# Per-pixel warp of 4 images on one core: where two pairs' item lists stand in the second first pass

## The chip, the cores and the metric

One core of a Trainium2 chip. The metric is the device time of one execution in microseconds (us), here the median of 3 runs. Engines: TensorE (PE, with its weight loads PEld), VectorE (DVE), ScalarE (ACT), GpSimd (POOL), and SyncE (SP), which issues most of the DMAs.

## What is computed

The input `x` is 4 images of 64 channels, 400 by 400 pixels, float32. Each pixel gets a centre and a step (two numbers each) from 1x1 convolutions, and from these a target pixel. Sources are scattered to their targets, the last writer wins, and the image is sampled bilinearly where each target was sent:

```python
offset = center * relu(step)
th = minimum(round(gh + offset[..., 0]), h - 1)
tw = minimum(round(gw + offset[..., 1]), w - 1)
tgt = mod(int(th * w + tw), h * w)
sample = grid_flat.at[tgt].set(grid_flat)
sampled = grid_sample_bilinear(feature, normalised(sample))
proped = sampled * prob + feature * (1 - prob)
out = feature * prob + proped * (1 - prob)
```

where `prob` is the sigmoid of a third 1x1 convolution.

## The kernel before

**Stages.** Two images are worked on together as a pair (64 channels each on 128 partitions), so there are 2 pairs. A tile is 8 image rows of a pair (1600 KB), and a pair has 50 tiles. The *first pass* goes over all 100 tiles: it computes the four offset products of each pixel, and writes the resampled rows, transposed to one row of 64 channels per pixel, to DRAM (`sampled_rows`). The *list* finds, from the products, for which pixels another source than their own wins (a near one, in the 3 by 3 neighbours, or a far one). POOL then moves those rows in DRAM by indirect DMAs. *Stage 3* reads `x` and `sampled_rows` again, transposes the rows back and blends them. Stage 3 of pair 0 may start only when POOL has moved the rows of pair 0.

**The loop of the first pass.** Each engine runs through g = 0 to 100 by its own program order. In loop g, PE transposes two chunks of tile g-1 (`to_mix`, L642), makes the products of tile g (L632), and then mixes (L662) and transposes the rest of g-1 (`mix_and_plain`, L647). ACT copies what PE leaves in PSUM (L731, L761, L771). SP stores the products of g-1 (L440), stores the sampled rows of g-2 (L450, L454), and loads tile g+2 into a ring of 4 (L431). *Tapped tiles* are those with image rows that the resampling changes: t = 0 to 15 and 25 to 31 of each pair. For these, DVE computes the resampled rows of tile g in loop g (`resample_rows`, L830 to L858) and copies the last 16 columns of g-1 (`evacuate`, L868); PE needs them in loop g+1. For the other tiles DVE has nothing to do but the list.

**The list.** Pixels are grouped by 8 tiles: `GROUPS` = 6 groups (0 to 5) and a tail of 2 tiles (group 6, `N_TAIL`). What happens to one group, with the engine that does it:

- SP `load_group` (L473, L465): the products come back from DRAM, once they have landed there and the plane buffer is free.
- DVE `parts[0]` to `parts[3]`: `add_offsets` (L993), `round_to_even` (L1007), `wrap` (L1020), `sort_out` (L1040 to L1075).
- SP `store_steps` (L507), after `sort_out` has written the steps; then SP `load_windows` (L519, L522), which waits until the steps of the next group have landed in DRAM.
- DVE `nears[0]` (`best_of`, L1104) and `nears[1]` (`keep`, L1128 to L1150); then SP `store_best` (L532).

At the end of a pair: `far_counts` (L1157), POOL sends the counts to DRAM and back into one row (L1398, L1400), `set_far_rounds` (L1177 to L1188), `far_items` (L1277 to L1308), `near_counts` (L1171), a second such trip, `set_near_rounds` (L1201) and `near_items` (L1236 to L1250), from which POOL runs on with the gathers (L1424 to L1437) and scatters (L1455 to L1515) of that pair.

**Where it stands.** Of the order of the list nothing is worked out by a scheduler. Every engine is in order, and the list's steps are called by hand at the end of loop g, by the tile number t within pair p (`first_pass` on SP and on DVE). Pair p's groups run behind its own tiles: a group's `load_group` at the tile after its last, its four parts at the next four, one for each. The end of pair 0's list (group 5 from `wrap` on, the tail, the windows from group 4 on, and the counts and items) can only come after tile 49 of pair 0. `early_drain` places it behind tiles 0 to 23 of pair 1, between the steps of pair 1's own first groups. The end of pair 1's list comes after the first pass, in `last_drain`. An engine that waits in a list step holds back all that stands behind it: SP its stores and loads, DVE the resampling of the next tapped tile.

## Time and profile before

| | |
|---|---|
| median of 3 runs | 2213.63 us (2213.30 to 2215.02) |
| profiled execution, its own time | 2217.05 us |
| its span in the profile | 2215.5 us |
| first pass of pair 0 | to 454 us |
| first pass of pair 1 | 454 to 955 us |
| end of pair 1's list | to 1036 us |
| stage 3 | 1037 to 2215 us |
| PE busy, DVE busy, ACT busy, POOL busy | 80%, 76%, 59%, 16% of the span |
| DMA moved | 859.78 MB, mean 388 GB/s |

The profile shows one execution. Tile boundaries are read where the products of a tile start on PE (L632). The DMA share is the mean busy share of the 16 DMA engines by the profile; in the stretches with most traffic it reads 1.01 to 1.03. The granted clock is given as a share of full speed.

### The profile page before, as it was taken

To read this page: it belongs to the slowest core of one execution; us is meant where nothing else is said; L and a number is where in the kernel's file an instruction comes from. 1 tells how busy PE (TensorE), PEld (TensorE's weight loads), DVE (VectorE), ACT (ScalarE), POOL (GpSimd) and SP (SyncE) were. 2 spreads that over 40 slices of the span, in tenths; PEclk is the share of its full clock that TensorE was granted. 3 is DMA by queue.
4 is the path that set the end of the run, shared out by engine and by line. 5 is a ranking of instruction groups with operands and counts; after the bars stand their busy time and mean duration, and the time that the engine had idled before them with its cause. 6 is when DMAs were issued, how large, how long until landed. Compare 5 with 4: busy or idle time off the path is not lost.

```text
span 2215.5 us, 27369 instructions
## 1 busy us (share of the span) xinstructions
PE 1778.9 (80%) x9000; PEld 1067.4 (48%) x9000; DVE 1678.6 (76%) x2564; ACT 1308.5 (59%) x1674; POOL 355.1 (16%) x307
## 2 busy tenths in 40 slices
PE   6989799878588798842788787888878888888886
PEld 3555455545355455421455455455445444445543
DVE  4443662575775762479999988899989999999998
ACT  5867666667466666522455555655565655665554
POOL 0000000030000525410555355610000000000000
PEclk9999999999799899976899999999999999999998
DMA  7999999999799999983899999999999999999996
GB/s 295 390 381 409 404 391 396 403 373 343 263 348 382 401 387 400 395 315 126 332 425 424 425 426 427 423 428 429 429 426 429 428 428 430 429 430 429 428 428 266
DMA packets 168839, 859.78 MB, mean 388 GB/s; under 512 B 40017, under 2 KB 76658, under 8 KB 117532
## 3 DMA queue, kind: packets, MB, share of 16 engines
q1 hardware_dynamic: 144636, 683.91, 77.2%
q10 hardware_dynamic: 14400, 163.85, 17.4%
q0 software_dynamic: 9696, 10.68, 1.5%
q8 instruction: 57, 0.93, 0.2%
q14 instruction: 50, 0.41, 0.1%
HBM read 513.07 MB, written 348.45 MB: 389 GB/s over the span
## 4 chain that ended last, share of the span: by engine, by line
DMA 32%; PE 29%; DVE 23%; issue 9%; SPq 4%; ACT 1%; DVEq 0%; ACTq 0%; POOLq 0%
DMA fbuf<-sampled_rows 18%; DMA ring<-x 11%; PE ps_a L691 6%; DVE obuf L1332 6%; PE ps_a L662 5%; PE ps_b L698 5%; DVE obuf L1324 4%; PE ps_a L642 4%; PE ps_b L632 4%; DVE first_only L1332 3%; PE ps_b L662 3%; DVE first_only L1324 2%; DMA steps<-obuf 2%; PE ps_b L642 2%; SPq L440 2%
## 5 line engine op out<-in xcount | busy, mean ns | idle before, releaser
L793 ACT ACTIVATE zbuf<-ps_b 128x800 f32<-128x800 f32 x400 | 329.3, 823 | 504.3 <-PE ps_b L698 487.8
L691 PE MATMUL ps_a<-ident,fbuf 128*128 128x128 f32 x2500 | 381.3, 295 | 281.0 <-DMA fbuf<-sampled_rows 132.5
L698 PE MATMUL ps_b<-ring,w_gt 128*128 128x400 f32 x1600 | 595.2, 518 | 4.8 <-ACT zbuf L793 4.7
L691 PEld LDWEIGHTS ps_a<-ident,fbuf 128*128 128x128 f32 x2500 | 289.5, 148 | 406.5 <-DVE obuf L1324 223.8
L698 PEld LDWEIGHTS ps_b<-ring,w_gt 128*128 128x128 f32 x1600 | 298.7, 197 | 249.7 <-ACT zbuf L793 88.7
L796 ACT ACTIVATE zbuf<-zbuf,mhalf 128x800 f32<-128x800 f32 x400 | 385.1, 963 | 13.0
L1324 DVE TENSOR_TENSOR obuf<-ps_a,ring 128x640 f32<-128x640 f32 x335 | 263.6, 820 | 41.6 <-PE ps_a L691 27.0
L771 ACT COPY fbuf<-ps_a 128x1024 f32<-128x1024 f32 x200 | 199.5, 1016 | 115.2 <-PE ps_a L662 115.1
L662 PE MATMUL ps_a<-first_only,mix 128*128 128x512 f32 x532 | 251.6, 605 | 9.9 <-ACT first_only L731 9.2
L1332 DVE SCALAR_TENSOR_TENSOR obuf<-zbuf,obuf 128x3200 f32<-128x3200 f32 x67 | 234.0, 3493 | 6.8
L1335 DVE TENSOR_TENSOR obuf<-ring,obuf 128x3200 f32<-128x3200 f32 x67 | 234.0, 3492 | 2.3
L642 PE MATMUL ps_a<-ident,ring 128*128 128x128 f32 x1226 | 182.9, 278 | 50.3 <-DVE rest L858 50.3
L632 PE MATMUL ps_b<-ring,w_off 128*32 128x400 f32 x1600 | 170.9, 534 | 48.7 <-DMA ring<-x 39.5
L642 PEld LDWEIGHTS ps_a<-ident,ring 128*128 128x128 f32 x1226 | 148.3, 144 | 80.3 <-DVE rest L858 53.1
L662 PEld LDWEIGHTS ps_a<-first_only,mix 128*128 128x128 f32 x532 | 96.0, 190 | 151.4 <-issue 151.4
L731 ACT COPY first_only<-ps_a 128x1024 f32<-128x1024 f32 x134 | 134.4, 1028 | 55.0 <-PE ps_a L642 55.0
L1104 DVE TENSOR_SCALAR obuf<-obuf 128x400 f16<-128x400 f16 (+1 forms) x126 | 21.7, 247 | 173.7 <-DMA obuf<-steps 173.2
L1488 POOL DMA_INDIRECT sampled_rows<-moved,pin x96 | 136.8, 1425 | 96.5 <-DMA moved<-near_rows 69.1
L1324 DVE TENSOR_TENSOR first_only<-ps_a,ring 128x640 f32<-128x640 f32 x165 | 129.7, 820 | 23.9 <-PE ps_a L691 16.6
L1429 POOL DMA_INDIRECT moved<-sampled_rows,pin x96 | 135.3, 1409 | 29.6 <-issue 29.6
L771 ACT COPY fbuf<-ps_b 128x1024 f32<-128x1024 f32 x100 | 101.6, 1016 | 60.0 <-PE ps_b L662 60.0
L662 PE MATMUL ps_b<-first_only,mix 128*128 128x512 f32 x268 | 129.8, 607 | 4.4 <-ACT first_only L731 4.1
(193 smaller groups left out, 1673.2 us busy)
## 6 DMA issues: line engine op xcount, KB each, us to landing
ring<-x SPq DMA_DIRECT2D x200, 1600.0 KB, 17.1
fbuf<-sampled_rows SPq DMA_DIRECT2D x100, 1600.0 KB, 24.1
sampled_rows<-fbuf SPq DMA_DIRECT2D x100, 1536.0 KB
out<-obuf ACTq DMA_DIRECT2D x67, 1600.0 KB, 11.7
out<-first_only ACTq DMA_DIRECT2D x33, 1600.0 KB, 11.7
products<-first_only SPq DMA_DIRECT2D x384, 25.0 KB
first_only<-products SPq DMA_DIRECT2D x48, 200.0 KB
sampled_rows<-fbuf SPq DMA_DIRECT2D x100, 64.0 KB
```

What stands on the lines that cost most here:

```text
L632: mm = pe.matmul(conv_v[y * QUAD:(y + 1) * QUAD, :], w_off[:, r, :], ring_v[:, g % XRING, rows * y + r, :], start=r == 0, stop=r == rows - ...
L642: mm = pe.transpose(banks[slot][0:size, y // 4, (y % 4) * P:(y % 4 + 1) * P], row[:, x0:x0 + size], ident[:, :])
L662: mm = pe.matmul(banks[slot][:, h, :], mix[:, c, :], tbuf[:, c, h * 512:(h + 1) * 512], start=True, stop=True)
L691: mm = pe.transpose(flat[:, r * P:(r + 1) * P], sampled[:, j * PART + r, :], ident[:, :])
L698: mm = pe.matmul(ps_b[:, (j % 2) * 2 + h, 0:W], w_gt[:, :], f[:, j * HALF + h, :], start=True, stop=True)
L771: nc.scalar.copy(f1_whole[:, g % FRING, c], banks[slot % SLOTS].rearrange("q h n -> q (h n)")).then_inc(s_em, 1)
L793: nc.scalar.activation(rows, ps_b[:, (j % 2) * 2:(j % 2) * 2 + HALF, 0:W], ACT.Sigmoid).then_inc(s_sg, 1)
L796: nc.scalar.activation(rows, rows, ACT.Square, bias=mhalf[:, 0:1]).then_inc(s_gq, 1)
L1324: nc.vector.tensor_tensor(o.rearrange(by_run, r=RUN)[:, :, run], flat_a[:, (k * PARTS + j) % 2, 0:PART * P].rearrange("p (r q) -> p q r", ...
L1332: ins = nc.vector.scalar_tensor_tensor(o, zbuf[:, k % 2, :], 0.25, o, ALU.subtract, ALU.mult)
L1335: nc.vector.tensor_tensor(o, f, o, ALU.subtract).then_inc(s_o, 1)
L1488: nc.gpsimd.indirect_dma_start(rows_d[p], bass.IndirectOffsetOnAxis(pin[:, c:c + 1], 0), moved[:, c * C:(c + 1) * C], None, bounds_check=F ...
```

## The change

The list is called at other tiles of pair 1; no step is added or left out, and the sizes of all are the same. Pair 0's tiles and `last_drain` are as before.

- The end of pair 0's list goes from tiles 0 to 23 of pair 1 to tiles 9 to 24. Behind tiles 0 to 8 DVE has no list work at all; `load_group(0, 6)` stays at tile 1 on SP. `set_far_rounds` and `far_items` go from tile 8 to 17, the last counts from tile 21 to 23, `set_near_rounds` and `near_items` from 23 to 24.
- Pair 1's own list gets a table of its own. It began with the load at tile 8; now the load of group 0 is at tile 20 and the first DVE part at 25. It ends at 49 as before: `parts[0]` and `parts[1]` of group 5 at 49, `nears` up to group 3 by 48.
- On SP, most loads of a group no longer stand at the tile whose products they wait for (groups 4 and 5 still do), and windows stand up to 3 tiles after the store of the steps that they wait for, but for `load_windows(1, 0)`, one tile after it.

```diff
@@ sync: first_pass (before.py 482)
                 group, u = t // GROUP - 1, t % GROUP
+                if g == GROUP:
+                    sp.wait_ge(s_pad, 32)
+                if p == 1:
+                    early_drain(t)
+                    late_list(t)
+                    return
                 if t >= GROUP and u == 0:
                     load_group(p, group)
-                if g == GROUP:
-                    sp.wait_ge(s_pad, 32)
                 if t >= 3 * GROUP and u == 1:
                     store_best(p, group - 2, N_MAIN)
                 if t >= GROUP and u == 5:
                     store_steps(p, group, N_MAIN)
                 if t >= 2 * GROUP and u == 6:
                     load_windows(p, group - 1, N_MAIN)
-                if p == 1:
-                    early_drain(t)
+
+            def late_list(t):
+                if t == 20:
+                    load_group(1, 0)
+                if t == 27:
+                    load_group(1, 1)
+                if t == 30:
+                    store_steps(1, 0, N_MAIN)
+                if t == 31:
+                    load_group(1, 2)
+                if t == 33:
+                    store_steps(1, 1, N_MAIN)
+                if t == 34:
+                    load_windows(1, 0, N_MAIN)
+                    load_group(1, 3)
...
@@ sync: early_drain (before.py 536)
-                if t == 4:
+                if t == 12:
                     store_steps(0, GROUPS - 1, N_MAIN)
-                if t == 7:
+                if t == 14:
                     load_windows(0, GROUPS - 2, N_MAIN)
-                if t == 9:
+                if t == 15:
                     store_steps(0, GROUPS, N_TAIL)
-                if t == 15:
+                if t == 18:
                     store_best(0, GROUPS - 2, N_MAIN)
                     load_windows(0, GROUPS - 1, N_MAIN)
-                if t == 18:
+                if t == 22:
                     store_best(0, GROUPS - 1, N_MAIN)
                     load_windows(0, GROUPS, N_TAIL)
-                if t == 23:
+                if t == 24:
                     store_best(0, GROUPS, N_TAIL)
@@ vector: first_pass (before.py 877), which calls late_list(t) for p == 1 in place of the five conditions
+            def late_list(t):
+                parts, nears = targets(1), near(1)
+                if t == 25:
+                    parts[0](0, N_MAIN)
...
+                if t == 28:
+                    parts[3](0, N_MAIN)
+                if t == 29:
+                    parts[0](1, N_MAIN)
...
+                if t == 32:
+                    parts[3](1, N_MAIN)
+                    parts[0](2, N_MAIN)
...
@@ vector: early_drain (before.py 896)
-                if t == 0:
+                if t == 9:
                     parts[2](GROUPS - 1, N_MAIN)
-                if t == 2:
+                if t == 11:
                     parts[3](GROUPS - 1, N_MAIN)
-                if t == 4:
+                if t == 13:
                     parts[0](GROUPS, N_TAIL)
                     parts[1](GROUPS, N_TAIL)
-                if t == 6:
+                if t == 14:
                     parts[2](GROUPS, N_TAIL)
                     parts[3](GROUPS, N_TAIL)
                     far_counts(0)
-                if t == 8:
+                if t == 16:
+                    nears[0](GROUPS - 2, N_MAIN)
+                    nears[1](GROUPS - 2, N_MAIN)
+                if t == 17:
                     set_far_rounds(0)
                     far_items(0)
-                if t == 13:
-                    nears[0](GROUPS - 2, N_MAIN)
-                if t == 14:
-                    nears[1](GROUPS - 2, N_MAIN)
-                if t == 16:
+                if t == 20:
                     nears[0](GROUPS - 1, N_MAIN)
                     nears[1](GROUPS - 1, N_MAIN)
-                if t == 21:
+                if t == 23:
                     nears[0](GROUPS, N_TAIL)
                     nears[1](GROUPS, N_TAIL)
                     near_counts(0)
-                if t == 22:
                     near_round(0, 1, 1, *SLICES[1])
-                if t == 23:
+                if t == 24:
                     set_near_rounds(0)
                     near_items(0)
```

Three places in the order of the instructions.

DVE, around `far_items` of pair 0 (it ends with `itf` and the branches of its loop), before: behind it stands tile 9's resampling (`rest`, `zbuf`).

```order
L1307 TENSOR_TENSOR tmp<-tmp,rival 128x2
L133 REGISTER_ALU
L1308 SCALAR_TENSOR_TENSOR itf<-tmp 128x2
L1275 REGISTER_ALU
L1275 COMPARE_AND_BRANCH
L830 COPY rest<-ring 128x8x16
L839 TENSOR_TENSOR zbuf<-ring 128x400
L845 SCALAR_TENSOR_TENSOR zbuf<-zbuf,ring 128x400
```

The same place in the change: behind `far_items` stands `best_of` of group 5, the step of tile 20.

```order
L1406 SCALAR_TENSOR_TENSOR itf<-tmp 128x2
L1373 REGISTER_ALU
L1373 COMPARE_AND_BRANCH
L1202 TENSOR_SCALAR obuf<-obuf 128x400 x9
L1213 TENSOR_TENSOR obuf<-obuf 128x400 x4
L1214 TENSOR_TENSOR obuf<-obuf 128x400 x2
L1215 TENSOR_TENSOR obuf<-obuf 128x400
```

`far_items` moved from ahead of a tapped tile to between untapped ones: no `resample_rows` stands between tile 15 and tile 25.

DVE, between the last static near round of pair 0 (`itn`) and its `set_near_rounds` (`rounds_f<-moved`), before: `best_of` of pair 1's group 0 stands there.

```order
L1245 MATCH_REPLACE first_only<-kn,first_only 128x600 x2
L1249 TENSOR_TENSOR itn<-tmp 128x16
L1250 TENSOR_TENSOR itn<-tmp 128x16
L1104 TENSOR_SCALAR obuf<-obuf 128x400 x9
L1115 TENSOR_TENSOR obuf<-obuf 128x400 x4
L1116 TENSOR_TENSOR obuf<-obuf 128x400 x2
L1117 TENSOR_TENSOR obuf<-obuf 128x400
L1118 TENSOR_TENSOR obuf<-obuf 128x400
L1177 TENSOR_REDUCE rounds_f<-moved 1x2
```

The change: nothing stands there, and `near_items` (whose last `itn` rows are the first here) is followed by tile 25's resampling.

```order
L1347 TENSOR_TENSOR itn<-tmp 128x16
L1348 TENSOR_TENSOR itn<-tmp 128x16
L1349 REGISTER_ALU
L1356 REGISTER_ALU
L1356 COMPARE_AND_BRANCH
L872 COPY rest<-ring 128x8x16
L893 SCALAR_TENSOR_TENSOR zbuf<-ring,zbuf 128x400 x2
L900 COPY rest<-zbuf 128x16 x2
L1091 SCALAR_TENSOR_TENSOR obuf<-first_only 128x400 x2
```

What moved there: `best_of` and `keep` of pair 1's group 0 are gone from around the near items, which stay ahead of tile 25's resampling.

SP, tiles 21 and 22 of pair 1, before: the steps of group 1 are stored behind tile 21's load, and the windows of group 0, which wait for their landing, stand behind tile 22's.

```order
L431 DMA ring<-x 128x3200
L507 DMA steps<-obuf 128x2x200
L440 DMA products<-first_only 16x400 x4
L450 DMA sampled_rows<-fbuf 128x3x1024
L454 DMA sampled_rows<-fbuf 16x8x128
L431 DMA ring<-x 128x3200
L519 DMA obuf<-steps 128x3x202 x2
L440 DMA products<-first_only 16x400 x4
```

The change, tiles 33 and 34 of pair 1: the same pair of steps, and `load_group(1, 3)` (`first_only<-products`) right behind.

```order
L432 DMA ring<-x 128x3200
L549 DMA steps<-obuf 128x2x200
L441 DMA products<-first_only 16x400 x4
L451 DMA sampled_rows<-fbuf 128x3x1024
L455 DMA sampled_rows<-fbuf 16x8x128
L432 DMA ring<-x 128x3200
L561 DMA obuf<-steps 128x3x202 x2
L474 DMA first_only<-products 32x8x200 x4
L441 DMA products<-first_only 16x400 x4
```

What moved: these steps went 12 tiles later, among tiles 32 to 49, and a load of a group now stands behind the windows.

## Rows read from the trace of the kernel before

**Rows 1.** The page, part 2: DMA in the 40 slices of the span
```profile
DMA  7999999999799999983899999999999999999996
```

**Rows 2.** Windows, copies of line L761 (one a tile): us, ACT busy, PEclk, DMA share, GB/s
```profile
22.00:84.00 62.00, 3.61 (x7) 1.00 0.88 329
84.00:155.00 71.00, 4.15 (x8) 0.95 0.99 388
155.00:220.00 65.00, 3.96 (x8) 1.00 1.02 403
472.00:542.00 70.00, 3.57 (x7) 0.96 0.96 347
542.00:639.00 97.00, 4.09 (x8) 0.84 0.79 284
639.00:709.00 70.00, 3.96 (x8) 0.98 1.03 379
```

**Rows 3.** Waits of 454 to 505, 541 to 622 and 709 to 736 us: us, times, longest
```profile
PE ps_a L642 <- DVE rest L858: 12.9, 2, 7.8
PE ps_a L642 <- DVE rest L858: 28.4, 2, 22.6
PE ps_a L642 <- DVE rest L858: 7.3, 1, 7.3
```

**Rows 4.** Timeline, POOL then DVE, 537 to 576 us: start, us, engine, line, operation
```profile
537.48 0.57 POOL L1398 DMA_DIRECT2D all_counts<-counts  x1 [31.09 <-DVE counts L1157]
551.95 0.41 DVE L1177 TENSOR_REDUCE rounds_f<-moved 1x2 f32<-1x256 f32 x1 [3.46 <-DMA moved<-all_counts]
575.35 0.28 DVE L830 COPY rest<-ring 128x128 f32<-128x128 f32 x1 [0.40 <-DVE itf L1308]
```

**Rows 5.** Timeline of DVE, 805 to 828 us: one group's four parts
```profile
805.72 1.06 DVE L993 SCALAR_TENSOR_TENSOR obuf<-first_only 128x400 f32<-128x400 f32 x2 [4.95 <-DMA first_only<-products]
817.33 0.37 DVE L1040 TENSOR_SCALAR obuf<-obuf 128x400 f32<-128x400 f32 x1
826.65 0.57 DVE L1075 TENSOR_TENSOR first_only<-obuf 128x400 f32<-128x400 f32 x1
```

**Rows 6.** DMA issues, 806 to 946 us: KB each, median us to landing
```profile
first_only<-products SPq DMA_DIRECT2D x4, 200.0 KB
obuf<-steps SPq DMA_DIRECT2D x4, 151.5 KB, 7.4
steps<-obuf SPq DMA_DIRECT2D x2, 100.0 KB, 17.8
```

**Rows 7.** Timeline, DVE, POOL, DVE, PE, 676 to 737 us
```profile
676.13 0.95 DVE L1104 TENSOR_SCALAR obuf<-obuf 128x100 f16<-128x100 f16 x9
682.51 0.54 POOL L1398 DMA_DIRECT2D all_counts<-counts  x1 [106.24 <-DVE counts L1171]
709.71 1.65 DVE L1104 TENSOR_SCALAR obuf<-obuf 128x400 f16<-128x400 f16 x9 [22.03 <-DMA obuf<-steps]
714.11 0.41 DVE L1177 TENSOR_REDUCE rounds_f<-moved 1x2 f32<-1x256 f32 x1
725.42 0.17 DVE L1250 TENSOR_TENSOR itn<-tmp 128x16 int32<-128x16 f32 x1
730.44 0.28 DVE L830 COPY rest<-ring 128x128 f32<-128x128 f32 x1
735.59 1.89 PE L632 MATMUL ps_b<-ring,w_off 128*32 128x400 f32 x12
```

**Rows 8.** Windows: us, PE, PEld, DVE, ACT, POOL busy, PEclk, DMA share, GB/s
```profile
806.00:946.00 140.00, 121.15 (x735) 70.38 (x727) 62.81 (x184) 84.95 (x120) 59.92 (x67) 0.99 1.03 398
```

**Rows 9.** Timeline, POOL 716 us, POOL 954 us, SP 985 us
```profile
716.93 0.20 POOL L1424 COPY pin<-itn 128x16 int32<-128x16 int32 x1 [26.33 <-issue]
954.59 1.26 POOL L1515 DMA_INDIRECT sampled_rows<-moved_far,toi  x1 [0.31 <-issue]
985.24 0.43 SPq L560 DMA_DIRECT2D fbuf<-sampled_rows  x1
```

More of the change, by code:

```diff
@@ L494, in first_pass @@
                     load_windows(p, group - 1, N_MAIN)
-                if p == 1:
-                    early_drain(t)
+            def late_list(t):
[12 more added lines that the diff above has]
+                    load_group(1, 3)
+                if t == 36:
+                    store_steps(1, 2, N_MAIN)
+                if t == 37:
+                    store_best(1, 0, N_MAIN)
+                if t == 38:
+                    load_windows(1, 1, N_MAIN)
+                if t == 39:
+                    store_steps(1, 3, N_MAIN)
+                if t == 40:
+                    load_group(1, 4)
+                if t == 41:
+                    store_best(1, 1, N_MAIN)
+                if t == 42:
+                    load_windows(1, 2, N_MAIN)
+                if t == 44:
+                    store_steps(1, 4, N_MAIN)
+                if t == 45:
+                    store_best(1, 2, N_MAIN)
+                if t == 46:
+                    load_windows(1, 3, N_MAIN)
+                if t == 48:
+                    load_group(1, 5)
+                if t == 49:
+                    store_best(1, 3, N_MAIN)
             def at_group(group, p):
@@ L879, in first_pass @@
                     parts, nears = targets(p), near(p)
-                    if t >= GROUP and 0 <= u < len(parts):
-                        parts[u](t // GROUP - 1, N_MAIN)
-                    if t == TILES - 1:
-                        parts[1](GROUPS - 1, N_MAIN)
-                    if t >= 2 * GROUP and t % GROUP == GROUP - 1:
-                        nears[0](t // GROUP - 2, N_MAIN)
-                    if t >= 3 * GROUP and t % GROUP == 0:
-                        nears[1](t // GROUP - 3, N_MAIN)
+                    if p == 1:
+                        early_drain(t)
+                        late_list(t)
+                    else:
+                        if t >= GROUP and 0 <= u < len(parts):
+                            parts[u](t // GROUP - 1, N_MAIN)
+                        if t == TILES - 1:
+                            parts[1](GROUPS - 1, N_MAIN)
+                        if t >= 2 * GROUP and t % GROUP == GROUP - 1:
+                            nears[0](t // GROUP - 2, N_MAIN)
+                        if t >= 3 * GROUP and t % GROUP == 0:
+                            nears[1](t // GROUP - 3, N_MAIN)
```

44 lines of the change are left out of this document (42 added, 2 removed).

## Prediction, made before the changed kernel was run

> **What bounds the kernel now.** I read the page first. In its 40 slices of 55.4 us the DMA digit is 9 nearly throughout [rows 1]; it is lower in the first slice, in slice 11 (554 to 609 us), in slices 18 to 20 (942 to 1108 us, the end of pair 1's list and the start of stage 3) and nowhere else. So the kernel is bound by its transfers, and a change of order can win only where they rest. Stage 3, 1037 to 2215 us, shows no such place, and the change does not touch it.
>
> Next, windows cut at tile boundaries, with one row for the tile counter [rows 2]. Pair 0 runs its tiles 1 to 7 in 62 us (22 to 84), 8 to 15 in 71 us, 16 to 23 in 65 us. Pair 1 takes 70, 97 and 70 us for the same ones (472 to 542, 542 to 639, 639 to 709). The DMA share in the last two of pair 1's is 0.79 and 1.03: the middle one has idle DMA engines, the third none. Together pair 1 loses 8 + 26 + 5 = 39 us to pair 0.
>
> Third, the waits of PE in these stretches [rows 3]. `PE ps_a L642 <- DVE rest` is PE at `to_mix`, held for the resampled rows of a tapped tile: 12.9 us in two waits, the longer one 7.8 (`sort_out` of pair 0's group 5, at tile 2); 28.4 us, of which 22.6 in one piece; and 7.3 us at tile 25. The piece of 22.6 is tile 8's list: POOL takes the counts at 537.48, they are back at 551.95, and `far_items` holds DVE until tile 9's resampling starts at 575.35 [rows 4]. The other 5.8 us are the cost of a full `sort_out` behind tile 12, which lasts 9.8 us from `L1040` to the end of `L1075` on DVE [rows 5].
>
> **The change, part by part.** All numbers are gains (+) or costs (-) at the start of the tile named, against the profiled execution.
>
> *Tiles 0 to 8 without list work.* The wait of 7.8 us goes; pair 0, which has no list there either, is 8 us faster over tiles 1 to 7: +8. The 5.1 us at tile 0 (12.9 less 7.8) stays: it comes from `add_offsets` and `round_to_even` of tile 49 of pair 0, which the change leaves.
>
> *`far_items` at tile 17.* Its hold of some 23 us falls among tiles 16 to 24, for which DVE resamples nothing, so the 22.6 us of PE go. `sort_out` of group 5 now stands at tile 11, ahead of a tapped tile, and costs what the one at tile 12 cost, 5.8 us; the latter goes. The short tail's `wrap`, `sort_out` and counts at tile 14 take under 10 us: 0 to 4, I take -2. Against pair 0 in its tiles 8 to 15, which holds one full `sort_out` too, pair 1 was 26 us slower: +26 - 2 = +24.
>
> *Tiles 16 to 23.* Pair 0 needed 65 us, pair 1 70, both with the DMA share over 1. In the change only the end of pair 0's list lies there and one early load: +5, between 0 and +5. At tile 24 the gain stands at 8 + 24 + 5 = 37.
>
> *Tile 25, the new late wait.* Here a longer chain ends. From tile 22 on: SP issues the tail's windows some 2.5 us into the tile (my estimate, for the handful of issues ahead), they land 7.4 us later [rows 6], `best_of` and `keep` of the tail and the counts take 6.4 (676.13 to 682.51), the trip through POOL 14.5 (537.48 to 551.95, [rows 4]), `set_near_rounds` and `near_items` 11.5 (714.11 to 725.6), the resampling 1.5 and the transposes up to the next products 3.7 (730.44, and 735.59) [rows 7]. Sum 47.5 us from the start of tile 22 to the start of tile 26. Four tiles at 8.1 to 8.8 us (65/8 to 70/8) are 32.4 to 35: PE is late by 12.5 to 15 us. Before it waited 7.3 us there [rows 3], for windows of pair 1's group 0 that landed at 709.71 ahead of the near items [rows 7]. So -6, between -3 (the counts come back faster) and -13 (windows that land as slowly as steps do, 17.8 us, or a wait of SP ahead of them).
>
> *Tiles 26 to 33.* `sort_out` stands at tile 28 as before. `add_offsets` and `round_to_even` of group 1 are new behind the tapped tiles 29 and 30: some 4 us each (the three parts ahead of a `sort_out` take 11.6 together [rows 5]) and so mostly hidden in a tile of 8: -1, between 0 and -3.
>
> *Tiles 34 to 49.* DMA share 1.03 over 15 tiles [rows 8]: each transfer that moves in here costs its full time. Moved in are one load of a group (4 x 200 KB), one store of steps (100), two groups' windows (4 x 151.5) and one store of the best (some 200, as much as one such load) [rows 6]: 1.7 MB, which at 398 GB/s is 4.3 us, and more with rows this short: -5, between -3 and -10. SP waits at one place where the windows follow their steps by one tile (34), before at two of these tiles (38 and 46), and the loads of groups 4 and 5 wait as they did: 0.
>
> *POOL.* Its chain for pair 0 runs from 716.93 to about 958 (954.59 and 1.26, and the landing) [rows 9], 241 us. In the change `set_near_rounds` ends near 690 (715 before, less 37, plus the late end of the counts). SP asked for the first rows of stage 3 at 985.24; it will ask near 960, and POOL is done near 931. 29 us of cover, as before: cost 0. If the cover goes, each further microsecond costs one.
>
> Sum: 8 + 24 + 5 - 6 - 1 - 5 = **25 us**. `last_drain` and stage 3 start earlier by that and last as long.
>
> **A second account.** In 472 to 639 us the DMA engines rested, against the 1.03 of the full stretches, for 0.07 x 70 + 0.24 x 97 = 28 us. No more than this can come back by share; by bytes (347 and 284 GB/s against 403) it is 10 + 29 = 39 us. What of it returns depends on new rests, above all at tile 25. 25 lies just under the lower ceiling. The Trainium skill, Perfetto Trace Analysis, section "Identifying the Most-Contended Engine", has DMA judged by the HBM's utilization and not by the engines' occupancy; by that rule the bytes' 39 would be the ceiling. The sum doesn't use it.
>
> The profiled execution, 2217.05 us, becomes 2192; against the median of the runs, 2213.63 (3.4 below it), I forecast **2188.6 us**. A measurement of this kernel can tell some 0.2%, 4.4 us, from no change.
>
> **The rivals.**
> - *The new chain at tile 25 eats most of it.* If the windows wait on SP behind a late `store_best`, or take 17.8 us to land, PE is 25 us late and the DMA engines rest again, as they did at 0.79 when PE stood for 22.6. Price 10 to 15 more: gain 10 to 15, 2199 to 2204. For it: five hand-overs in a row. Against it: the full `sort_out` at pair 0's tile 12 left the share of that window at 0.99 [rows 2], so the queued transfers cover a short one. Chance 0.20.
> - *Slower: SP's waits among tiles 32 to 49.* There DVE has group 1's `sort_out`, group 2 and `nears` of group 0 in five tiles, at 10, 21 and 9 us (by [rows 5] and `best_of` from 709.71 to 714.11 with `keep` from 725.6 to 730.44 [rows 7]): 40 us in about 43. If DVE falls behind, SP's stores of steps and best wait for it, and behind them stand the next products, rows and load, where the transfers have no slack. It decides from 3 us a wait on: ten such stores cost 30 us, more than the 25: 5 us slower, 2219. Against it: DVE was busy for 62.8 of the 140 us [rows 8], and what moves in is one group's work and a half, some 40. Chance 0.05. The Trainium skill, Perfetto Trace Analysis, section "Optimization Strategy", advises to interleave regimes that lean on different engines; the change pulls pair 1's list out of the tiles where it was interleaved and packs it into half of them, so by that advice it would be this rival.
> - *No change.* The time won by tile 24 is given back since the transfers, not PE, set the pace of all that follows, and the 37 us were only stored in queues. Each tile moves the same bytes, so this needs the rests to return elsewhere, as after tile 25. Within 4 us of 2213.6. Chance 0.05. That the change doesn't do what it says is no case: the orders of the two programs show each step at its tile.
> - *More than forecast.* The ceiling by bytes is reached: 33 to 39 us, 2175 to 2181. Chance 0.06.
>
> **How the numbers follow.** Forecast 0.64, with its own range of 17 to 32 us (the ends of the parts above, not all at once): 2182 to 2197. Taking in the first rival up to a gain of 9: 2181 to 2204.5. Faster by over 0.2%: 0.64 + 0.20 + 0.06 = 0.90; the same 0.05; slower 0.05.
>
> **What would show it.** Right: windows over pair 1's tiles 1 to 7 in 62 us; no wait of PE over 8 us before tile 25; `far_items` between tiles 17 and 22 with PE at work; tile 26's products 25 to 33 us earlier than 735.6; DMA share near 1 in tiles 8 to 15; POOL's last scatter before SP's first load of stage 3. Wrong: a wait of over 20 us at tile 25, waits of SP for steps or best of over 5 us each after tile 32, or the first stage 3 load waiting for POOL.

## The result and the profile after

The changed kernel takes 2209.05 us (median of 12 runs, 2202.41 to 2211.35) against 2214.86 us of the kernel before (12 runs on the same chip, 2212.14 to 2217.61). The ratio is 0.9971, with an interval from 0.9962 to 0.9980: faster by 6.4 us, 0.29%. I had forecast 25 us with a range that ended at a gain of 9. The sign was right, and about a quarter of the gain came. The profiled execution took 2210.12 us, with a span of 2208.6; before it was 2217.05 and 2215.5, so the two profiles differ by 6.9 us, close to the 6.4 of the ratio, and can be compared.

The page of the changed kernel, part 2, DMA in 40 slices of the span (it answers to [rows 1]):

```profile
DMA  7999999999999999984899999999999999999996
```

Slice 11 reads 9 now, where it read 7, and slice 19 reads 4 for 3. By this row nothing else has happened; a slice of 55 us is too long to show where the gain went. Windows cut at the tile boundaries do. Here they are for the changed kernel (us, ACT busy of the copies at L803, one a tile; granted PE clock, DMA share, GB/s); they answer to [rows 2] and [rows 8], and behind the boundaries of tiles 24 and 25 they are cut more finely:

```profile
474.00:536.00 62.00, 3.58 (x7) 1.00 0.99 380
536.00:609.00 73.00, 4.12 (x8) 0.98 0.98 376
609.00:678.00 69.00, 3.95 (x8) 0.98 1.02 375
689.00:698.00 9.00, 0.50 (x1) 0.81 1.04 255
698.00:704.00 6.00, 0.00 (x0) 0.65 1.03 401
704.00:712.00 8.00, 0.00 (x0) 0.50 0.95 385
712.00:720.00 8.00, 0.00 (x0) 0.50 0.18 44
720.00:728.00 8.00, 0.49 (x1) 0.98 0.58 219
791.00:939.00 148.00, 7.39 (x15) 0.94 1.02 388
```

Tiles 1 to 15 went as forecast, 62 and 73 us for what took 70 and 97; tiles 16 to 23 took 69 us for 70, where 5 had been forecast to go. The share of tiles 8 to 15 rose from 0.79 to 0.98. Then, from the end of tile 25 on, the DMA engines fall to 0.18 for 8 us and to 0.58 for 8 more. The waits of PE in 474 to 609 us and in 689 to 721 us, DVE's in the second stretch, and SP's in 697 to 721 us (us, times, longest; the PE rows answer to [rows 3]):

```profile
PE ps_a L684 <- DVE rest L900: 9.6, 5, 3.9
...
PE ps_a L684 <- DVE rest L900: 20.2, 1, 20.2
DVE rounds_f L1275 <- DMA moved<-all_counts: 12.3, 1, 12.3
...
SPq L432 <- PE ps_a L684: 17.0, 1, 17.0
```

The waits of PE in tiles 1 to 15, with the one of 22.6 us among them, have become 9.6 in five pieces, none over 3.9. The 7.3 us at tile 25 have become 20.2 in one. The last row links that wait to the DMA engines: SP's next load of a tile (L432) needs a buffer of the ring that PE has yet to read, so SP stood for 17.0 us, from 701.6 to 718.6, and issued nothing while the transfers already queued ran out.

Read with the other windows, the transfers give the whole account. A window's length times its share is called *DMA time* here. Divided by 1.03, the share of full engines, it is what the window would last if they never rested; what is left of the window's length is *rest*.

| stretch, start of tile | length before, after | DMA time before, after | rest before, after |
|---|---|---|---|
| 1 to 24 of pair 1 | 237, 204 | 215.9, 203.3 | 27, 7 |
| 24 to 49 of pair 1 | 237, 261 | 243.9, 257.1 | 0, 11 |
| 1 to 49 together | 474, 465 | 459.8, 460.4 | 28, 18 |

(The first row is the sum of the three windows of [rows 2] and of the first three above. The third is the windows 472 to 946 before, share 0.97, and 474 to 939 after, share 0.99. The second is their difference; a share has two digits, so over 470 us a rest is good to some 2 us.)

So of the 33 us won by tile 24, 20 are rest that went and some 12 to 13 are DMA time that was only put off: the transfers of pair 1's own list. All of it came back after tile 24, with 11 of new rest on top. What stays is 9 us. Pair 1's tile 1 began 1.6 us later than in the profile before (474.0, 472.4), with the code ahead of it the same but for what stands behind tile 0, and from tile 49 to the end the kernels took 1269.9 and 1269.3 us. That makes the 6.9.

The timeline of the changed kernel from tile 22 to tile 26, SP, DVE, POOL and PE (start, us, engine, line, operation, idle before and its releaser; it answers to [rows 7]):

```profile
660.23 1.22 PE L674 MATMUL ps_b<-ring,w_off 128*32 128x400 f32 x12
...
665.81 1.43 SPq L574 DMA_DIRECT2D best_source<-obuf  x1
667.34 3.42 SPq L561 DMA_DIRECT2D obuf<-steps  x2
670.80 2.97 SPq L564 DMA_DIRECT2D around<-first_steps  x1
...
679.55 0.95 DVE L1202 TENSOR_SCALAR obuf<-obuf 128x100 f16<-128x100 f16 x9 [18.52 <-DMA obuf<-steps]
...
685.94 0.54 POOL L1496 DMA_DIRECT2D all_counts<-counts  x1 [32.42 <-DVE counts L1269]
...
703.45 0.41 DVE L1275 TENSOR_REDUCE rounds_f<-moved 1x2 f32<-1x256 f32 x1 [12.35 <-DMA moved<-all_counts]
...
714.40 0.17 DVE L1348 TENSOR_TENSOR itn<-tmp 128x16 int32<-128x16 f32 x1
...
720.23 1.55 PE L674 MATMUL ps_b<-ring,w_off 128*32 128x400 f32 x16
```

This is the chain that I had added up to 47.5 us. It took 60.0, from 660.23 to 720.23:

| step | forecast | measured |
|---|---|---|
| start of tile 22 to the first windows issue | 2.5 | 7.1 |
| to the windows landed, `best_of` starts (679.55) | 7.4 | 12.2 |
| `best_of`, `keep`, counts (to 685.94) | 6.4 | 6.4 |
| the counts' trip (to 703.45) | 14.5 | 17.5 |
| `set_near_rounds`, `near_items` (to 714.57) | 11.5 | 11.1 |
| resampling and transposes (to 720.23) | 5.2 | 5.7 |

DVE's work was priced right to half a microsecond. What was off is SP and the transfers. SP had more to issue ahead than the handful I assumed (+4.6). The trace of the kernel before had a measured row for this very step, which the prediction did not use: there the tail's windows are issued 6.4 us after the products of their tile 18 start.

```profile
654.72 1.55 PE L632 MATMUL ps_b<-ring,w_off 128*32 128x400 f32 x16
...
661.16 2.85 SPq L519 DMA_DIRECT2D obuf<-steps  x2
```

The windows landed later than the 7.4 us of [rows 6] (+4.8, of which 1.2 is the start of the second of the two issues). For the changed kernel's L561 in 660 to 700 us the trace has:

```profile
DMA to landing us min/median/max: 9.6/10.3/11.0
```

Behind them SP issues `around` (L564), which `best_of` reads too and which the sum had left out; it cost nothing, as DVE came to it at 680.41 us without a wait. The trip of the counts took 3.0 us more. The share was 1.03 in 537 to 552 us before as well, so full engines alone do not explain why the transfers were slower this time; that stays open. Nor did four tiles take 32.4 to 35 us: the chain of 60.0 less the wait of 20.2 is 39.8. So a part of the longer chain fell into time that the tiles took anyway. Tile 26 started 15.4 us earlier than before (735.6), and not the 31 that the sum had there.

The other points to look at, from the timeline: POOL's last scatter is issued at 947.05 us and SP's first load of rows for stage 3 at 977.86, so the cover is as it was. The far items run from 623.69 to 652, and from 609 to 689 PE waits nowhere for DVE. The waits of SP over 791 to 939 us (tiles 34 to 49):

```profile
SPq L474 <- DMA products<-first_only: 8.1, 1, 8.1
SPq L561 <- DMA steps<-obuf: 4.9, 1, 4.9
```

### The profile page after: what moved, and what is told of

Read it like the earlier page. It is cut to its first block, busy times and chain, and to the rows that moved or that the text cites. A ratio compares the mean times of both kernels' runs of the same rounds, so it can differ in the third digit from the quotient of the medians.

```text
span 2208.6 us, 27373 instructions
## 1 busy us (share of the span) xinstructions
PE 1779.0 (81%) x9000; PEld 1064.6 (48%) x9000; DVE 1680.9 (76%) x2564; ACT 1307.8 (59%) x1674; POOL 340.4 (15%) x307
## 4 chain that ended last, share of the span: by engine, by line
DMA 36%; PE 26%; DVE 21%; issue 8%; SPq 6%; ACT 2%; DVEq 0%; ACTq 0%; POOLq 0%
DMA fbuf<-sampled_rows 20%; DMA ring<-x 13%; PE ps_a L733 6%; PE ps_b L740 6%; DVE obuf L1430 5%; PE ps_a L704 5%; DVE obuf L1422 4%; PE ps_b L674 3%; PE ps_a L684 3%; SPq L441 2%; DVE first_only L1430 2%; PE ps_b L704 2%; DVE first_only L1422 2%; PE ps_b L684 2%; DMA steps<-obuf 1%
## 5 line engine op out<-in xcount | busy, mean ns | idle before, releaser
L733 PE MATMUL ps_a<-ident,fbuf 128*128 128x128 f32 x2500 | 374.7, 292 | 282.1 <-DMA fbuf<-sampled_rows 138.9
L733 PEld LDWEIGHTS ps_a<-ident,fbuf 128*128 128x128 f32 x2500 | 284.3, 147 | 406.3 <-DVE obuf L1422 222.2
L704 PE MATMUL ps_a<-first_only,mix 128*128 128x512 f32 x532 | 256.2, 615 | 10.4 <-ACT first_only L773 9.8
```

Of the source, the lines that this page charges most:

```text
L704: mm = pe.matmul(banks[slot][:, h, :], mix[:, c, :], tbuf[:, c, h * 512:(h + 1) * 512], start=True, stop=True)
L733: mm = pe.transpose(flat[:, r * P:(r + 1) * P], sampled[:, j * PART + r, :], ident[:, :])
```

## The experiments

**Theory.** From tile 1 to tile 49 of pair 1 the time is the DMA time, which is the same in all orders of the list to within some us, plus the rest of the DMA engines. A wait of PE costs only the rest that it makes, and DMA time moved from one stretch to another wins nothing. So the changed kernel lost against the forecast by the rest at tile 25. That a length is DMA time and rest is arithmetic; what the runs can test is whether the DMA time stays the same, whether added traffic adds to it, and where a wait of PE makes rest. **First rival:** SP's waits among tiles 32 to 49, packed more densely by the new list, ate it. **Second rival:** transfers moved into the full stretch cost more there than where they came from, so that a move costs by itself. **Third:** in this kernel PE's waits add up, and any list work ahead of a tapped tile costs its length.

The column "us" is the median; each ratio is to the kernel before on the same chip, with its 95% interval. The kernel before had a median of 2218.90 us on the chip of experiments 1 to 4 and of 2214.48 on that of 5 to 8, so rows are compared by their ratios and not by their medians. The columns "tile 24" and "tile 49" are the start of that tile's products on PE, in us from the start of tile 1's, in the profiled execution. DMA time and rest are as above, from the one window from tile 1 to tile 49 (its length is the column "tile 49", rounded; for the changed kernel 474 to 939 us, share 0.99). With two digits of the share, both are good to some 2 us.

| kernel | us | ratio | tile 24 | tile 49 | share | DMA time | rest |
|---|---|---|---|---|---|---|---|
| before | 2214.86 | 1 | 236.4 | 473.7 | 0.97 | 460 | 28 |
| changed | 2209.05 | 0.9971 (0.9962 to 0.9980) | 204.3 | 464.6 | 0.99 | 460 | 18 |
| near items at 26 | 2199.80 | 0.9919 (0.9903 to 0.9936) | 204.6 | 456.7 | 1.01 | 462 | 9 |
| old end, new list | 2217.26 | 0.9991 (0.9980 to 1.0002) | 230.9 | 474.6 | 0.97 | 461 | 28 |
| two SP waits gone | 2208.98 | 0.9956 (0.9940 to 0.9971) | 204.1 | 463.7 | 0.99 | 459 | 18 |
| group 0 earlier | 2197.20 | 0.9904 (0.9887 to 0.9921) | 204.9 | 452.7 | 1.01 | 458 | 9 |
| tile 49 free | 2195.64 | 0.9915 (0.9901 to 0.9929) | 205.2 | 451.4 | 1.00 | 452 | 13 |
| near items at 32 | 2225.13 | 1.0041 (1.0024 to 1.0059) | 206.6 | 451.0 | 1.01 | 456 | 9 |
| 3.2 MB more, tiles 38, 43 | 2204.20 | 0.9947 (0.9932 to 0.9962) | 207.5 | 465.2 | 1.00 | 465 | 14 |
| 3.2 MB more, tiles 9, 10 | 2216.38 | 1.0007 (0.9998 to 1.0016) | 236.6 | 475.5 | 0.98 | 466 | 23 |

### 1. The near items behind the tapped tiles

```diff
@@ vector: late_list, early_drain (changed kernel)
-                if t == 25:
+                if t == 24:
                     parts[0](0, N_MAIN)
-                if t == 26:
+                if t == 25:
                     parts[1](0, N_MAIN)
...
-                if t == 24:
+                if t == 26:
                     set_near_rounds(0)
                     near_items(0)
```

> The changed kernel with pair 0's set_near_rounds and near_items behind tile 26 instead of 24, and add_offsets and round_to_even of pair 1's group 0 behind 24 and 25. Theory (the late wait at tile 25 took the gain back): PE's wait of 20 us at tile 25 goes, one of 6 to 8 us comes at tile 27; at tile 28 the kernel is 12 us ahead of the changed one, and at the end 6 to 12 us: 2197 to 2203. Rival (transfers: what is won ahead of tile 34 is given back in the full stretch behind it, since the bytes are the same): ahead by 12 us at tile 28 too, but less than 3 us at tile 49 and at the end: 2206 to 2209.

Measured: 0.9919 against the changed kernel's 0.9971; 11.5 us by the ratios, 7.9 by the tiles (464.6 to 456.7). The two profiled executions differ by 3.6 us more ahead of tile 1, in code that both kernels share. At tile 28 the kernel was 6.9 us ahead (255.2 against 262.0 from tile 1), not the 12 that I had expected. The waits of PE in 670 to 730 us and the windows of the same stretch, whose first is tile 24's and 25's:

```profile
PE ps_a L684 <- DVE rest L900: 5.7, 1, 5.7
```

```profile
675.00:698.00 23.00, 1.00 (x2) 0.93 1.02 314
698.00:726.00 28.00, 1.02 (x2) 0.77 1.03 404
726.00:781.00 55.00, 3.02 (x6) 0.93 0.94 349
781.00:927.00 146.00, 7.39 (x15) 0.94 1.03 393
```

Two parts of the third window, and PE's wait in 735 to 750 us:

```profile
726.00:750.00 24.00, 1.01 (x2) 0.86 0.98 368
750.00:758.00 8.00, 0.49 (x1) 0.97 0.57 211
...
PE ps_b L684 <- DVE rest L900: 4.3, 1, 4.3
```

The wait of 20.2 us is gone, and one of 5.7, for the near items themselves ahead of tile 27, leaves the share at 1.03. The 0.94 in the next six tiles shows a smaller rest, 5 us, of which 3.6 lie in 750 to 758 us, behind the wait of 4.3 us for `sort_out` at tile 28. So the shorter wait was followed by more rest than the longer one; what was queued at either was not looked at. The theory's main point stands: the loss sat at tile 25, and moving the near items by two tiles, and two parts of group 0 by one, brought most of it back. How much each of these two moves gave was not run.

### 2. Only pair 1's new list, with the old end of pair 0's

The kernel before with the changed kernel's `late_list`; `early_drain` stays behind tiles 0 to 23.

```diff
@@ sync, vector: early_drain (changed kernel), all conditions back, of which two
-                if t == 17:
+                if t == 8:
                     set_far_rounds(0)
                     far_items(0)
...
-                if t == 24:
+                if t == 23:
                     set_near_rounds(0)
                     near_items(0)
```

> The end of pair 0's list as before the change (tiles 0 to 23), pair 1's list as in the change (tiles 25 to 49). Theory: PE waits some 22 us at tile 9 as before, so nothing is won by tile 24, but the near items stand right behind tile 23 with no windows of pair 1 ahead of them, so tile 25's wait of 7 us goes; the new list loses some 8 us in tiles 33 to 49: 2211 to 2217, the same as before the change. If the far items' place is not what won the 30 us by tile 24, this kernel is at tile 24 more than 10 us ahead of the kernel before. If the new list costs nothing in tiles 33 to 49, it ends 7 us or more below the kernel before, near 2206.

The ratio is 0.9991, with 1 in its interval. Windows of it, tiles 1 to 15, 16 to 23 and 24 to 48:

```profile
471.00:627.00 156.00, 7.71 (x15) 0.90 0.87 323
627.00:702.00 75.00, 3.96 (x8) 0.98 1.02 366
702.00:946.00 244.00, 12.35 (x25) 0.95 1.02 389
```

PE's waits for the resampled rows from tile 1 to 49, of the kernel before (472 to 946 us) and then of this one (471 to 946):

```profile
PE ps_a L642 <- DVE rest L858: 43.3, 6, 22.6
PE ps_b L642 <- DVE rest L858: 4.7, 1, 4.7
...
PE ps_a L684 <- DVE rest L900: 31.8, 6, 19.8
PE ps_b L684 <- DVE rest L900: 3.5, 1, 3.5
```

Its tile 24 comes 5.5 us earlier than before and its tile 49 0.9 us later: what the empty tiles win until 24 by putting off transfers is given back in full. The rest, 28 us, is the same. PE waits 12.7 us less (35.3 against 48.0) and nothing is won, which speaks against the third rival. So pair 1's new list wins nothing by itself, and the gain of the change needs the later end of pair 0's list, with `far_items` among it. The later end with the old list of pair 1 was not run; that the new list makes room for it is therefore argued and not shown.

### 3. Two waits of SP taken away

```diff
@@ sync: late_list (changed kernel)
                 if t == 34:
-                    load_windows(1, 0, N_MAIN)
                     load_group(1, 3)
+                if t == 35:
+                    load_windows(1, 0, N_MAIN)
...
-                if t == 40:
-                    load_group(1, 4)
                 if t == 41:
+                    load_group(1, 4)
                     store_best(1, 1, N_MAIN)
```

> The changed kernel with two list steps one tile later on SP: load_windows(1, 0) behind tile 35 instead of 34, and load_group(1, 4) behind 41 instead of 40, so that SP does not stand for the 4.9 and 8.1 us in which it waited for their transfers to land. Rival (SP's waits in the full stretch cost the 7.5 us): ahead of the changed kernel by 5 to 8 us, 2201 to 2204. Theory (there the transfers themselves set the pace, and SP's waits hide behind queued ones): within 2 us of the changed kernel, 2207 to 2211.

The two waits, 13.0 us together (4.9 and 8.1), are gone, but two others came: `store_best` (L574) now waits for DVE. Its row in 784 to 932 us, and SP's longest waits in the same tiles of the kernel before (806 to 946 us):

```profile
SPq L574 <- DVE obuf L1236: 8.7, 2, 6.1
...
SPq L519 <- DMA steps<-obuf: 13.1, 2, 6.7
SPq L473 <- DMA products<-first_only: 7.0, 1, 7.0
```

So this run takes only some 4 us of SP's waits away. Tile 49 comes 0.9 us earlier (463.7, 464.6), and the rest is 18 us again. The ratios give 3.3 us (0.9956, 0.9971) with intervals that overlap and that allow up to some 7, and its profiled execution began tile 1 some 6 us earlier (468.1, 474.0) for no reason in the code; how much of the 3.3 is the edit's stays open. What puts the first rival out as the cause of 16 us is the kernel before: SP waited 20.1 us in the list's steps there, more than the changed kernel's 13.0, in a stretch that was 7.3 us shorter. And while SP waited in the changed kernel the DMA engines did not rest: the share over these tiles is 1.02.

### 4. Group 0 into the room behind tile 21

Built on experiment 1: all four parts of pair 1's group 0 stand behind tile 21, before the tapped tiles begin again, and each later group moves one step forward, on SP as well.

```diff
@@ vector: late_list (experiment 1)
-                if t == 24:
+                if t == 21:
                     parts[0](0, N_MAIN)
-                if t == 25:
                     parts[1](0, N_MAIN)
-                if t == 27:
                     parts[2](0, N_MAIN)
-                if t == 28:
                     parts[3](0, N_MAIN)
-                if t == 29:
+                if t == 24:
                     parts[0](1, N_MAIN)
...
```

> As the kernel with the near items at tile 26, and pair 1's group 0 wholly behind tile 21 on DVE, in the 18 us in which DVE waited for the last windows; all later groups come one step earlier (first windows at tile 32, sort_out of group 2 at 32). Theory: the near items' chain starts some 4 us later and costs 3 to 4 us more at tile 27; the stretch from tile 33 on holds one group's traffic less and gives back 3 to 5: within 3 us of the kernel with the near items at 26, so 2196 to 2206. Rival (DVE's lateness in tiles 32 to 36 holds SP and costs the loss there): 5 to 8 us ahead of that kernel.

The fastest ratio of the study, 0.9904, but its interval (0.9887 to 0.9921) overlaps that of experiment 1, so that it beats the kernel before and the changed one is shown, and that it beats experiment 1 is not. The ratios put it 3.3 us ahead of experiment 1, between the 3 that the theory allowed and the 5 where its rival began, so the run does not decide between these two. In the trace tile 49 comes 4.0 us earlier than there, with the same rest of 9; the DMA time is 458 against 462, a difference hardly beyond what the share's two digits can tell. PE's waits in 680 to 730 us, and the windows of tiles 24 and 25, then 26 and 27:

```profile
PE ps_a L684 <- DVE rest L900: 9.2, 2, 6.1
```

```profile
676.00:701.00 25.00, 0.99 (x2) 0.87 1.03 329
701.00:726.00 25.00, 1.00 (x2) 0.85 1.03 401
```

PE waits 6.1 and 3.1 us, and the share stays at 1.03: no rest shows in these two windows. Over tiles 1 to 49 PE waits for DVE 23.2 us here and 19.2 in experiment 1, and yet this kernel reaches tile 49 earlier. With experiment 2 this is what speaks against the third rival.

### 5. The last wait in front of the stretch

Built on experiment 4: `add_offsets` and `round_to_even` of pair 0's group 5 leave tile 49 of pair 0, where PE waits some 7 us for the next tapped tile.

```diff
@@ vector: first_pass, early_drain (experiment 4)
-                        if t >= GROUP and 0 <= u < len(parts):
+                        if GROUP <= t < TILES - 1 and 0 <= u < len(parts):
                             parts[u](t // GROUP - 1, N_MAIN)
-                        if t == TILES - 1:
-                            parts[1](GROUPS - 1, N_MAIN)
...
+                if t == 7:
+                    parts[0](GROUPS - 1, N_MAIN)
+                if t == 8:
+                    parts[1](GROUPS - 1, N_MAIN)
```

> As the kernel with group 0 at tile 21, and the two parts of pair 0's group 5 that stood behind its tile 49 (add_offsets, which waits 10 us for its planes, and round_to_even) moved behind tiles 7 and 8 of pair 1, with the load of the tail's products at tile 9. PE's wait of 5 us at tile 0 goes. Theory (from tile 1 to 49 of pair 1 the time is that of the transfers plus the time in which the DMA engines rest; a wait of PE counts only where they rest): they did not rest at tile 0, share 1.03, so at most 3 us are won: 2194 to 2198. Rival (PE's waits set the time): 8 to 10 us are won, 2187 to 2189.

No further gain: 0.9915, over 0.9904 with intervals that overlap. The waits in 440 to 475 us say why:

```profile
PE ps_a L684 <- DVE rest L900: 7.5, 1, 7.5
DVE rest L872 <- DMA ring<-x: 7.4, 1, 7.4
```

PE waits for DVE as long as before (7.1 us in experiment 4, not the 5 that I had taken for it), but DVE now waits for the tile of `x` itself. The list had been standing in a gap that the transfer makes anyway: the share is 1.02 and 1.03 there (440 to 471 us in experiment 4, 440 to 470 here). Theory and rival both took it for granted that PE's wait would go. It did not, so this run does not decide between them; it shows that this wait is set by the load of `x` once the list is out of its way.

### 6. The near items too late for POOL

Experiment 1 with the near items at tile 32, behind all tapped tiles.

```diff
@@ vector: early_drain (experiment 1)
-                if t == 26:
+                if t == 32:
                     set_near_rounds(0)
                     near_items(0)
```

> As the kernel with the near items at tile 26, but at tile 32, where no tapped tile follows. PE has no wait for them at all: at tile 49 some 5 us ahead of that kernel by the rests that go. But POOL, which needs 240 us from there, starts near 765 instead of 705 and is done near 1010; SP asks for the first rows of stage 3 near 955. Theory: the cover of POOL's chain is gone and each microsecond beyond counts: stage 3 starts some 50 us late, 2240 to 2260. If POOL is quicker without the first pass beside it, the lower end.

Slower than before, 1.0041 (1.0024 to 1.0059). Waits of SP over 900 to 1100 us, and the timeline of POOL and SP where stage 3 begins:

```profile
SPq L602 <- POOLq L1647: 32.7, 1, 32.7
```

```profile
994.95 0.99 POOL L1613 DMA_INDIRECT sampled_rows<-moved_far,toi  x1 [0.30 <-issue]
...
997.35 0.34 SPq L602 DMA_DIRECT2D fbuf<-sampled_rows  x1
```

I had expected 2240 to 2260 us and was too high: SP came to its first load at 964.6 us (997.35 less the wait), not near 955, and POOL's last scatter was issued at 995, not done near 1010, so 32.7 us were lost instead of some 50. Up to tile 49 this is the better order: 451.0 against 456.7. From there to the end it takes 1306.5 us against 1270.7, since SP stands 32.7 us at its first load for stage 3 until POOL is done with pair 0. So POOL's cover is real, and it ends between a shift of the near items of two tiles and one of eight. The earlier tile 49 has most likely the same cause: some of POOL's moves had not been made yet (POOL is busy 87.7 us in the window, against 122.3 in experiment 1), and their traffic was missing from the stretch (DMA time 456 against 462). This agrees with the Trainium skill, DMA: Bandwidth & Descriptors, section "Issuing engines are not separate DMA queues", by which transfers run on the same 16 engines and interleave, whichever engine started them.

### 7 and 8. The same added traffic in a full stretch and in one with rest

Two copies of 1600 KB from one place in DRAM to another, which nobody waits for until the end. Once on top of experiment 1, behind tiles 38 and 43; once on top of the kernel before, behind tiles 9 and 10, where it had its rest.

```diff
@@ sync: late_list (experiment 1)
+                if t in (38, 43):
+                    sp.dma_start(extra_d[int(t > 38)], x_v[0, :, 0:ROWS, :]).then_inc(s_extra, 16)
@@ sync: first_pass (before)
+                if p == 1 and t in (9, 10):
+                    sp.dma_start(extra_d[t - 9], x_v[0, :, 0:ROWS, :]).then_inc(s_extra, 16)
```

> As the kernel with the near items at tile 26, with two transfers added that nobody waits for until the end, each a copy of 1.6 MB from DRAM to DRAM, behind tiles 38 and 43 of pair 1. Theory (transfers set the pace there): each costs its own time on the 16 engines, 4 us, as much as a load of a tile: 8 us later at tile 49 and at the end, 2206 to 2210. Rival (there is slack in the queues): under 3 us.

> The kernel before, with the same two copies of 1.6 MB added behind tiles 9 and 10 of pair 1, where the DMA engines rested 23 us. Theory: they fall into the rest and cost 0 to 2 us: ratio to the kernel before 1.000 to 1.001. Rival (any added traffic costs its time): 8 us, ratio 1.0036.

In the full stretch the 3.2 MB cost 8.5 us at tile 49 (465.2, 456.7) and 6.2 by the ratios (0.9947, 0.9919); at tile 38, where the first copy is added, the two kernels were level (349.4 and 349.9 us from tile 1). At the place of rest the copies cost 0.2 at tile 24 (236.6, 236.4), 1.8 at tile 49 (475.5, 473.7) and 1.5 by the ratio, whose interval contains 1. Windows of the second, tiles 1 to 7 and 8 to 15 (us, granted clock, DMA share, GB/s):

```profile
468.00:538.00 70.00, 0.95 0.96 351
538.00:636.00 98.00, 0.84 0.87 315
```

The share of tiles 8 to 15 rises from 0.79 to 0.87 while their length stays near 97 us: the traffic went into the rest. So traffic has a price in a full stretch and next to none where the engines rest. The second rival's premise holds, then, but in the change it is no loss of its own: the DMA time of tiles 1 to 49 is 460 us before and after, and what the moved transfers cost after tile 24 (13 us of DMA time) had been saved before it.

## Why the prediction was right in sign and wrong in size

- **What bounds the kernel, and where the rest is**: right. The rest of tiles 8 to 15 came with `far_items` at tile 8: the change took PE's wait of 22.6 us and the rest away, and with the old end back (experiment 2) a wait of 19.8 us and the rest are back. One slip without effect: the last slice of the page reads 6, so the DMA digit is lower in one more place than I listed.
- **"Tiles 0 to 8", "`far_items` at tile 17", "Tiles 16 to 23"**: forecast 37 us at tile 24, measured 32 by the tiles (236.4 to 204.3): 8 in the first window and 24 in the second, as forecast, and none in the third, where I had 5 (69.8 us from tile 16 to 24 before, 69.7 now). The share there was over 1 before and after, so the list work taken out of these tiles brought nothing. That the first window came out at 8 is in part luck. I had put the wait of 7.8 us at tile 2 and the one of 5.1 at tile 0; it is the other way round, as PE's rows show (before at tile 0 and behind tile 2, then the changed kernel at tile 0):

```profile
468.82 0.48 PE L642 MATMUL ps_a<-ident,ring 128*128 128x128 f32 x1 [7.80 <-DVE rest L858]
502.15 0.48 PE L642 MATMUL ps_a<-ident,zbuf 128*128 128x128 f32 x1 [5.09 <-DVE rest L858]
...
470.44 0.47 PE L684 MATMUL ps_a<-ident,ring 128*128 128x128 f32 x1 [7.36 <-DVE rest L900]
```

Only the 5.1 could go, and by the account above some 2 of the 8 us are rest that went (4.8 to 2.4) and nearly 6 are DMA time put off. In the second window 19 of the 24 are rest and 5 are DMA time.
- **"Tile 25, the new late wait"**: this is the step that failed. Forecast -6, between -3 and -13; measured -15 at tile 26 (32.1 to 17.0 in the tiles' starts). The mechanism was named, and its DVE half priced right. The chain was mis-sized: 47.5 us forecast, 60.0 measured, and PE's wait was 20.2 us where the sum had 12.5 to 15. The hand-overs in it were each priced at a quick value: 2.5 us for SP where it took 7.1 (and 6.4 in the kernel before), 7.4 for windows that took 12.2 from the first issue, and 14.5 for a trip that took 17.5. No slack was left to hide this in. The first rival put 0.20 on this place and 10 to 15 us of gain. It had the right place, but neither of its causes came: the windows did not wait behind a late `store_best`, and they landed after at most 11.0 us, not 17.8. The changed kernel came out at 6 to 9, below even that rival, since the steps ahead of and behind tile 25 were short too. Experiment 1 shows the place: 8 to 11.5 us come back when the near items and two parts of group 0 are moved.
- **"Tiles 34 to 49"**: forecast -5, between -3 and -10; measured -7.3 (16.4 at tile 34 to 9.1 at tile 49). In range, but the price of a byte was low. The windows have 55.7 MB before (140 us at 398 GB/s) and 57.4 MB now (148 at 388): the 1.7 MB that I had counted. Their DMA time went from 144.2 to 151.0 us, which is 6.6 us of full engines, where 1.7 MB at 398 GB/s are 4.3; rest is about 1 us more. Experiment 7 has 8.5 us for 3.2 MB there. Why these bytes were dearer was not run; the prediction had named their short rows.
- **"POOL", cost 0**: right, and experiment 6 shows the edge.
- **The slower rival**, SP's waits after tile 32: 13 us in two waits, against 20.1 before. It didn't happen. By the Trainium skill, Perfetto Trace Analysis, section "Optimization Strategy", interleaving regimes can help; the change packs pair 1's list more densely and the DMA engines stayed full (share 1.02 over tiles 34 to 48), so in this kernel less interleaving was not what cost the time.
- **The second account**: it was the better tool, and I used only half of it. It said that 28 us of rest could come back. Read to its end, it says what a net gain is: old rest less new rest. New rest was in the sum only by the 6 us at tile 25, and the remaining 7 of tiles 1 to 23 nowhere: 28 - 7 - 11 = 10, where 9 was measured at tile 49. That the sum of 25 lay "just under the ceiling" should have been a warning, for it left 3 us for all rest that remains, with a chain of five hand-overs in the middle. The ceiling by bytes, 39 us, was never near: the most that any kernel here won at tile 49 was 22.7 us (473.7 to 451.0). The Trainium skill, Perfetto Trace Analysis, section "Identifying the Most-Contended Engine", judges DMA by the HBM's utilization and not by occupancy; in 689 to 698 us of the changed kernel the share is 1.04 at 255 GB/s, and in the six us after it 1.03 at 401 GB/s. Here the bytes did not tell whether the engines had time left, and the share did.

Two of the signs that I had named for being wrong or right decide it in the profile: the wait at tile 25 is over 20 us, and tile 26's products come 15.4 us earlier instead of 25 to 33. Of the 16 us between the forecast and the measured 9 at tile 49, tile 25 has 9, the start (37 against 32) 5, and tiles 34 to 49 2.

## What to carry to other kernels

Where transfers bound a stretch, write its time as DMA time plus rest, and price an edit by the rest it removes less the rest it makes; time won by postponing transfers is not won. A chain of hand-overs through SP and DMA is priced with the spread of its rows and not with the quick ones, and with rows of the same step where the trace has them. A wait of PE is covered as long as the transfers already issued last: here waits of 5.7 to 7.5 us left the share at 1.02 to 1.03, one of 20.2 us made 11 us of rest, and one of 4.3 us that came later in experiment 1 was still followed by a short rest. The length of the wait alone doesn't tell; the share in the windows behind it does.

## What the runs showed that I had not expected

- **The DMA engines stay full long into a wait, and then empty at once.** In the changed kernel PE stands from 696.4 to 716.6 us; the share is 1.03 and 0.95 until 712, then 0.18 until 720 and, with PE running again, 0.58. A wait of 20.2 us made 11 us of rest. Experiments 1 and 4 have waits of 5.7 to 6.1 us at the same step, with a share of 1.03.
- **The granted clock of TensorE was at its lower level for most of the wait**: it reads 0.65 over 698 to 704 us, then 0.50 (the lower of its two levels, 1.2 GHz) until 720, and 0.98 in the 8 us after. It had read 0.81 over 689 to 698 us too, most of which PE worked. In the three windows of tiles 1 to 23 it reads 0.98 to 1.00. What it cost is not shown: from the end of PE's wait to the products of tile 26 it is 3.6 us in both kernels (716.6 to 720.2; 732.0 to 735.6 before, where 728 to 736 reads 0.50 as well).
- **The same code drifts by some us between profiled executions.** Pair 1's tile 1 starts anywhere from 468.1 to 474.0 us over nine kernels that have pair 0's tiles 1 to 49 in common. A few us between two spans are therefore read from the tiles of pair 1, counted from its tile 1, or from medians.
